# Residual products ahead of the transposes, and the last tile's transposes in two banks, in a Perceiver layer with an FP4 feed-forward

**Profiler page.** The page is one execution under the profiler, slowest core; times in us unless marked ns, Lnnn a source line. Parts: engine busy times, 40 slices in busy tenths (PEclk is TensorE's granted clock), DMA queues, the critical chain, the costliest instruction groups (busy, mean ns, idle before and its releaser), DMA issues.

```text
span 485.6 us, 5951 instructions
## 1 busy us (share of the span) xinstructions
PE 383.7 (79%) x1877; PEld 303.2 (62%) x1880; DVE 446.5 (92%) x686; ACT 361.3 (74%) x950; POOL 8.1 (2%) x25
## 2 busy tenths in 40 slices
PE   0796757998997997997997997991999789637754
PEld 0585546886885886885886885891986445313333
DVE  4559999999999999999999999999998869899993
ACT  1359887998998988988978888885437577666764
POOL 2100100000000000000000000000000000000000
PEclk9999887999999999999999999996799999868888
DMA  7930500040140040040041041022020000000001
GB/s 234 355 103 1 173 0 2 24 129 23 34 135 7 22 130 22 12 137 26 5 132 39 2 130 45 1 90 85 0 88 0 0 3 0 1 0 0 24 22 43
DMA packets 27070, 27.65 MB, mean 57 GB/s; under 512 B 1184, under 2 KB 26784, under 8 KB 27040
## 3 DMA queue, kind: packets, MB, share of 16 engines
q1 hardware_dynamic: 26736, 27.27, 17.7%
q0 software_dynamic: 160, 0.01, 0.0%
q10 hardware_dynamic: 144, 0.00, 0.0%
HBM read 26.22 MB, written 1.05 MB: 56 GB/s over the span
## 4 chain that ended last, share of the span: by engine, by line
DVE 75%; issue 11%; PE 8%; ACT 5%; POOL 1%; POOLq 0%
DVE focus_words L1247 8%; DVE focus_words L1263 8%; DVE sorted L1286 4%; DVE level L1272 4%; DVE level L1273 4%; DVE merge L1299 4%; DVE sorted L1287 4%; DVE sorted L1191 3%; DVE amax L1160 2%; DVE sorted L1292 2%; DVE sorted L1291 2%; DVE keymax L1289 2%; DVE merge L1297 2%; PE bank L808 2%; DVE rank L1310 2%
## 5 line engine op out<-in xcount | busy, mean ns | idle before, releaser
L808 PE MATMUL bank<-WkT,rows_T 128*128 128x256 f32 x512 | 127.1, 396 | 32.9 <-ACT rows_T L426 32.9
L808 PEld LDWEIGHTS bank<-WkT,rows_T 128*128 128x128 f32 x512 | 96.8, 197 | 50.4 <-ACT rows_T L426 38.5
L902 PE MATMUL bank<-ctx_words,focus_words 128*128 128x257 f32 x512 | 115.6, 384 | 3.5 <-ACT focus_words L525 3.5
L902 PEld LDWEIGHTS bank<-ctx_words,focus_words 128*128 128x128 f32 x512 | 99.7, 197 | 16.2 <-ACT focus_words L525 5.5
L513 ACT ACTIVATE focus_words<-focus_words,shift,ff 128x256 f32<-128x256 f32 x136 | 79.8, 590 | 0.6
L479 ACT ACTIVATE focus_words<-bank 128x256 f32<-128x256 f32 x136 | 50.2, 381 | 27.3 <-PE bank L808 27.3
L525 ACT ACTIVATE focus_words<-focus_words,row_scale 128x256 f32<-128x256 f32 x136 | 56.2, 513 | 12.8 <-DVE row_scale L1265 12.8
L426 ACT ACTIVATE rows_T<-bank 128x512 f32<-128x512 f32 x78 | 44.4, 595 | 18.4 <-PE bank L781 18.4
L1247 DVE SCALAR_TENSOR_TENSOR focus_words<-focus_words,key_and,key_xor 128x2048 int32<-128x2048 int32 x17 | 39.9, 2345 | 8.2 <-ACT focus_words L479 8.2
L781 PE MATMUL bank<-ident,ctx_words 128*128 128x128 f32 x256 | 38.4, 279 | 3.8 <-DMA ctx_words<-in_ctx_dram 3.1
L1330 DVE TENSOR_TENSOR mask<-focus_words,fifth 128x2048 bf16<-128x2048 f32 x17 | 39.0, 2292 | 0.5
(11 more groups left out here) (192 smaller groups left out, 586.3 us busy)
## 6 DMA issues: line engine op xcount, KB each, us to landing
ctx_words<-in_ctx_dram SPq DMA_DIRECT2D x32, 512.0 KB, 3.9
ctx_words<-in_L_ffn_gate_w_dram SPq DMA_DIRECT2D x2, 1024.0 KB, 7.9
ctx_words<-in_L_ffn_up_w_dram SPq DMA_DIRECT2D x2, 1024.0 KB, 8.8
xs<-in_x_dram SPq DMA_DIRECT2D x4, 256.0 KB, 5.0
ctx_words<-in_L_ffn_down_w_dram SPq DMA_DIRECT2D x2, 512.0 KB, 9.5
ctx_words<-in_L_ffn_down_w_dram SPq DMA_DIRECT2D x1, 1024.0 KB, 5.0
out_dram<-xs SPq DMA_DIRECT2D x3, 256.0 KB, 2.1
gateT<-in_L_attn_W_qkv_dram SPq DMA_DIRECT2D x1, 512.0 KB, 6.3
```

The source lines that it names most:

```text
L808: ins = pe.matmul(proj_bank[m][:, t * D:(t + 1) * D], rows_T[:, m % 2, 2 * t + k, :], WT[:, k, :], start=(k == 0), stop=(k == KT - 1))
L902: ins = pe.matmul(sum_bank[k][:, 0:GW], heads_half(expo[slot][:, t, :], k), ctx_ring[:, s, t, :], start=(s == 0 and t == 0), stop=(s == PE ...
```

**Old kernel.**

| what | us |
|---|---|
| measured time, median of 3 | 488.05 |
| span of the profiled execution | 485.6 |
| VectorE busy | 446.5 (92%) |
| TensorE busy | 383.7 (79%) |
| ScalarE busy | 361.3 (74%) |
| eight transposes of tile 6, start and length | 476.51, 0.62 |
| eight transposes of tile 7, start and length | 478.04, 0.62 |
| VectorE's last codes, start and length | 477.29, 0.69 |

**Reference program.**

```python
def nvfp4_linear(x, w, s_in):
    xq = fake_quant_nvfp4(x, s_in)        # blocks of 16: an FP8 scale and 16 FP4 codes
    wq = fake_quant_nvfp4(w, fp4_global_scale(w))
    return jnp.einsum('bsh,oh->bso', xq, wq)

gate_out = nvfp4_linear(x, gate_w, s_in[0])
up_out = nvfp4_linear(x, up_w, s_in[0])
hidden = silu(gate_out) * up_out
x = x + nvfp4_linear(hidden, down_w, s_in_down[0])    # x in the linear: the layer norm of x
```

**Modification.** The residual product becomes a function of its own, `residual`. That of a chunk's first tile is issued ahead of both tiles' transposes; that of the second tile stays between the two tiles' down products, but in the last chunk it is issued ahead of the transposes too. The last tile's transposes go to two banks, blocks 0 to 3 to `oct_bank[1]` and blocks 4 to 7 to bank 0; ScalarE copies the first four and VectorE the other four, and the last tile's down products wait for VectorE's copy ahead of the fifth.

```diff
@@ -79,6 +79,7 @@
         proj_bank = bank[2:4] + bank[6:8]
         sum_bank = bank[4:6]
         oct_bank = bank[6:8]
+        last_half_bank = bank[0]
 
 
         ctx_words = sb("ctx_words", [P, PER_BATCH * T * GW])
@@ -270,6 +271,7 @@
         hid_done = sem("hid_done")
         hid_fp4_ready = sem("hid_fp4_ready")
         ident_out_ready = sem("ident_out_ready")
+        last_oct_half = sem("last_oct_half")
         down_in_psum = sem("down_in_psum")
         rows_out_ready = sem("rows_out_ready")
         stored = sem("stored")
@@ -671,7 +673,9 @@
                 act.wait_ge(oct_in_psum, FFN_OCTS + 2 + t + 1)
                 if t >= 2:
                     act.wait_ge(down_in_psum, t - 1)
-                act.activation(hid_fp4T[:, t % 2, :, :], oct_bank[t % 2][:, :].bitcast(BF16).rearrange("p (k c) -> p k c", k=8),
+                blocks = slice(0, 4 if t == T - 1 else 8)
+                act.activation(hid_fp4T[:, t % 2, blocks, :],
+                               oct_bank[t % 2][:, :].bitcast(BF16).rearrange("p (k c) -> p k c", k=8)[:, blocks],
                                ACT.Copy).then_inc(oct_in_sbuf, 1)
 
             def finish_rows(c):
@@ -1030,20 +1034,29 @@
                 pe.wait_ge(oct_in_sbuf, FFN_OCTS + t + 1)
                 for b in range(8):
                     at = (t % 2) * HIDDEN + b * P
-                    ins = pe.transpose(oct_bank[t % 2][:, :].bitcast(BF16)[:, b * P:(b + 1) * P],
+                    dst, col = (last_half_bank, b - 4) if t == T - 1 and b >= 4 else (oct_bank[t % 2], b)
+                    ins = pe.transpose(dst[:, :].bitcast(BF16)[:, col * P:(col + 1) * P],
                                        hid_fp4[:, at:at + P], ident_b[:, :])
                 ins.then_inc(oct_in_psum, 1)
 
-            def down(t):
+            def down_dst(t):
+                return (bank[4] if t == T - 1 else bank[4 + t // 2 % 2])[:, (t % 2) * D:(t % 2 + 1) * D]
+
+            def residual(t):
 
                 c = t // 2
-                dst = (bank[4] if t == T - 1 else bank[4 + c % 2])[:, (t % 2) * D:(t % 2 + 1) * D]
                 if c >= 2:
                     pe.wait_ge(rows_out_ready, c - (t < T - 1))
-                pe.matmul(dst, ident_out[:, :], xs[:, t, :], start=True, stop=False)
+                pe.matmul(down_dst(t), ident_out[:, :], xs[:, t, :], start=True, stop=False)
+
+            def down(t):
+
                 pe.wait_ge(oct_in_sbuf, FFN_OCTS + 2 + t + 1)
                 for k in range(HIDDEN // P):
-                    ins = pe.matmul(dst, hid_fp4T[:, t % 2, k, :], downT[:, k, :], start=False, stop=(k == HIDDEN // P - 1))
+                    if t == T - 1 and k == 4:
+                        pe.wait_ge(last_oct_half, 1)
+                    ins = pe.matmul(down_dst(t), hid_fp4T[:, t % 2, k, :], downT[:, k, :], start=False,
+                                    stop=(k == HIDDEN // P - 1))
                 ins.then_inc(down_in_psum, 1)
 
             project_out(2)
@@ -1095,9 +1108,15 @@
             for c in range(CHUNKS):
                 for i in range(4 * c + 6, min(4 * c + 10, 4 * CHUNKS)):
                     gate_up(i)
+                more = c + 1 < CHUNKS
+                residual(2 * c)
+                if not more:
+                    residual(2 * c + 1)
                 hidden_oct(2 * c)
                 hidden_oct(2 * c + 1)
                 down(2 * c)
+                if more:
+                    residual(2 * c + 1)
                 down(2 * c + 1)
 
 
@@ -1618,6 +1637,10 @@
                         clip_q(tile[u])
                         settle()
                         times_fp8(5 + c, hid_fp4, hid_fp4_ready, tile[u])
+            dve.wait_ge(oct_in_psum, FFN_OCTS + 2 + T)
+            dve.tensor_copy(hid_fp4T[:, (T - 1) % 2, 4:8, :],
+                            last_half_bank[:, :].bitcast(BF16)[:, 0:4 * P].rearrange("p (k c) -> p k c", k=4))\
+                .then_inc(last_oct_half, 1)
 
 
 # ---- launch: one core; inputs and outputs as the reference has them ----
```

**After the run.** New time over old: 0.9970, so close to no change.

The changed kernel takes 486.21 us (median of 20 runs, 485.41 to 487.88), against 487.92 us for the kernel before in the same measurement (20 runs, 486.69 to 489.81). The ratio is 0.9970, with a 95% interval of 0.9961 to 0.9979: a gain of 1.0 to 1.9 us, about 1.5 us in the middle. The means of the 20 runs are 1.5 us apart too (487.84 and 486.33), the medians 1.7 us.

What follows compares the result with a forecast made beforehand. TensorE alone was taken to bound the end behind VectorE's last codes; with 1.71 us of residual products moved, products end at 482.1 instead of 483.0, gaining 0.9 us, or 1.7 at a risen clock. Forecast 486.9 us, 485.9 to 488.0.

Steps and rivals of the forecast that it cites:

- The early chunks: Chunks 0 to 2: VectorE's quantising sets the pace and TensorE waits for codes, so moving a residual product changes nothing.
- The split into two banks: Last tile's copies: tile 7's are done before its down products with or without two banks, so the split buys nothing.
- The wait of tile 7's residual product: Last chunk: it waits for chunk 2's rows until 476.52 and delays tile 6's transposes by about 0.43 us, to 476.95.
- the term that was mis-sized: Clock over the last down products: 0.94 us before, 1.7 if wholly in the half clock; gain 0.9 us, or 1.7 if risen.
- the first case: Tail: the last products fall wholly into the half clock and take 1.7 us, ending at 482.1 instead of 483.0, gain 0.9.
- the sum: Last chunk's times added up: tile 6's down products start about 478.7, end 480.4; all products end 482.1, gain 0.9 us.
- The sum's other case: Tail: the clock has risen by the last products, and the gain is 1.7 us.
- the two likeliest classes: Whole kernel time: within 0.3% of before, chance 0.57, and faster by over 0.3%, chance 0.37.

**Why the prediction was right in direction and range, and too small in size.**

**The main cause.** The two residual products of the last chunk, 0.86 and 0.85 us, mostly at the half clock, used to run behind VectorE's last codes, where TensorE alone decides the end. The change puts them into time in which TensorE was idle or waiting. With the residual products moved in every chunk and no split, the kernel took 486.09 us against 487.72 for the one before (ratio 0.9969, 0.9956 to 0.9981); the whole change has 0.9970. With the moves of chunks 0 to 2 alone nothing was gained, and nothing with the split alone, so the gain is that of chunk 3's residual products.

**What bounds the kernel there.** The prediction said that the end of the chain is TensorE's row of products behind the last codes. That was right: the tail, from the end of VectorE's last codes to the end of ScalarE's last copy, shrank from 5.53 to 4.80 us in the first pair of profiles. The residual products took 1.71 us out of it; 0.79 us came back because fewer of the sixteen down products ran at the full clock, and 0.18 us because the row began later.

**The early chunks.** It said that moving a residual product in chunks 0 to 2 changes nothing, as VectorE sets the pace. Right: with those moves alone the ratio to before was 1.0005 (0.9993 to 1.0017).

**The split into two banks.** It said that the two half copies buy nothing, as one copy is done before it is needed. Right within what can be measured: the split alone gave 0.9999 (0.9987 to 1.001). One copy takes 1.02 us and eight down products 1.71 us at the half clock, so the copy hides. At the full clock eight products take about 0.9 us and the copy no longer quite hides: with the residual products moved and no split, in an execution at the full clock, the weight load waited 0.17 us for it. The prediction didn't look at this case.

**The wait of tile 7's residual product.** It has to wait for the copied rows of chunk 2 and then holds back tile 6's transposes. The prediction had the product take 0.43 us and the transposes begin at 476.95, 0.50 us behind their codes (475.76 + 0.69 = 476.45 before the change). In the trace they began 0.66 us behind, 0.12 us until the product could start (477.26, codes ready at 477.14) and 0.54 us of its own. So the down products began 0.86 us behind the last codes (479.52 - 478.66) where 0.7 was forecast. With that product issued between the two tiles' transposes, tile 6's began 0.05 us behind the codes, and the kernel took 485.77 us, which can't be told from 486.21. What this delay costs in time is therefore not shown.

**The clock: the term that was mis-sized.** The prediction took the last products to fall wholly into the half clock, for a gain of 0.9 us, and gave 1.7 us for the case in which the clock had risen. The first profile agrees with the first case: sixteen products in 3.44 us (3.4 forecast), 0.73 us less tail. But the measured gain is 1.5 us (1.0 to 1.9). Each of the two cases took one level of the clock for the whole row of products, and the executions show mixtures. Four executions of the changed kernel had tails of 4.80, 4.74, 4.32 and 4.31 us, 4.54 on average; in the last two the half clock came earlier, over the transposes, and the last products ran at 2.4 GHz. With the residual products moved and no split, one execution ran the whole tail at the full clock in 3.35 us. In the old order four traces (the kernel before, the split alone, the early moves alone, and the one with ten unused products ahead of the last chunk's transposes) had tails of 5.53, 5.51, 5.40 and 5.53 us, each with the half clock over all or most of tile 6's eight down products; their average is 5.49 us. So 5.49 - 4.54 = 0.95 us of the gain is seen in the tails. That this is near the 0.9 us of the sum is in part luck: in the case that the sum describes, with the half clock over the last products, the tail shrank by 0.73 us, and the mean comes out higher only because in two of the four executions the clock rose before the end. The sum's other case, all of the last products at the full clock, showed in none of these four executions.

The Trainium skill ("TensorE: Matmul & The Clock Gate", Part 1: The HAM clock gate) says that the clock's observation runs freely and isn't reset by the kernel's start, so that the same kernel shows a different stretch at the lower clock from run to run. The traces here agree that the stretch differs from run to run: the same kernel's sixteen products took 2.43, 2.57, 3.39 and 3.44 us in four executions.

**What stays open.** The other half microsecond (1.5 - 0.95) isn't seen in a trace. It doesn't lie ahead of the tail in the traced executions: VectorE's last codes are ready at 477.85 us on average in the four of the changed kernel and at 477.88 in the four of the old order. But three of the four traced executions of the old order were faster than the mean of their kernel. Span and time differ by 1.7 to 1.8 us in every run, so the 485.6 us of the kernel before stand for about 487.35 us, half a microsecond under the mean of 487.84 of its 20 runs; the traced one of the split alone took 487.23 us (mean 487.53), that of the early moves alone 487.02 (mean 487.74). The four of the changed kernel average 486.28 us, against 486.33 for its 20 runs. That the old order loses this half microsecond in its tail, in slower executions than the traced ones, fits the numbers, but wasn't shown.

**The number.** 486.9 us was forecast, 485.9 to 488.0, and 486.21 us measured. The forecast is 1.15 us below the 488.05 it started from, between the 0.9 and 1.7 us of the sum's two cases, and the prediction doesn't say how it weighed them. The measured 1.5 us lies between them as well, but only 0.95 us of it is accounted for by the tail, the only place where the prediction looked for it. The measured -0.30% lies on the line between the two likeliest classes.

**What to carry to other kernels.**

Where one engine alone decides the end, an operation of it whose inputs have long been ready can save up to its full duration if it is put into idle time ahead; the same move in the chunks that another engine paces was worth nothing. What is left behind it may give part of the gain back: here the first pair of profiles shows 1.71 us taken out and about 1 us given back, by a lower clock over the remaining products and a later start. Before moving it, look for what its own wait will hold back in an in-order queue: here it was put ahead of transposes whose codes came first. And where the granted clock changes within the tail, one profile gives one placement of it: look at several executions before a term of the sum is taken from it.

**What the runs showed of the hardware that was not expected.**

- Ten unused products ahead of the last chunk, about 2.3 us of work that nobody reads, made the changed kernel faster: 485.06 us, ratio to before 0.9944 (0.9931 to 0.9957), against 0.9970 for the change alone. In the profiled execution the clock stayed at 2.4 GHz to the end and the tail took 3.28 us. In the old order the same products left two groups of times over 1 us apart (485.26 to 485.95, and 487.06 to 487.95).
- VectorE copies a 128x512 bf16 block out of PSUM in 0.43 us; ScalarE needs 0.60 us for the same form and 1.02 us for 128x1024.
- GpSimd's first select began between 13.45 and 14.16 us in the profiled executions, in kernels that are alike up to there, and VectorE's next work waited for it. That is half the size of the effect measured here, so spans of two single profiles can't show it.
- The start of the kernel has a second spread of this size. From the end of that wait to VectorE's first sorting step (`key_and`, `key_xor`) the changed kernel took 13.99 us in one execution (15.88 to 29.87) and 13.10 in another (15.30 to 28.40). TensorE's first row of eight products with `WqT` took 2.88 and 1.99 us there, though the profile gives a granted clock of 1.00 for both. The cause stays open.
